# Column statistics of both graph norms taken from turned tiles of h during attention

**Profile.** The page is one execution under the profiler, slowest core; times in us unless marked ns, Lnnn a source line. Parts: engine busy times, 40 slices in busy tenths (PEclk is TensorE's granted clock), DMA queues, the critical chain, the costliest instruction groups (busy, mean ns, idle before and its releaser), DMA issues. The chain is left out here.

```text
span 960.9 us, 20931 instructions
## 1 busy us (share of the span) xinstructions
PE 767.5 (80%) x8224; PEld 701.6 (73%) x8224; DVE 654.5 (68%) x1492; ACT 474.9 (49%) x946; POOL 32.9 (3%) x30
## 2 busy tenths in 40 slices
PE   3777889859975977998997399988774999883498
PEld 2555666639974977998997298887663888873498
DVE  5887999973336555334446789998386999876732
ACT  1899989850012012112113488987345988851200
POOL 1000000000002000000000000000030000005000
PEclk8897999979987997999997589999856999996699
DMA  2200000008930000000002000000001599839101
GB/s 72 62 10 11 9 5 2 1 12 312 415 142 1 2 1 1 2 1 1 2 1 103 31 16 15 19 2 1 5 1 31 119 191 197 174 57 248 28 22 31
DMA packets 95541, 56.58 MB, mean 59 GB/s; under 512 B 88216, under 2 KB 89674, under 8 KB 95048
## 3 DMA queue, kind: packets, MB, share of 16 engines
q1 hardware_dynamic: 94238, 53.04, 20.1%
q10 hardware_dynamic: 1194, 2.06, 0.7%
HBM read 9.65 MB, written 24.97 MB: 36 GB/s over the span
## 5 line engine op out<-in xcount | busy, mean ns | idle before, releaser
L598 PE MATMUL banks<-y_sb,adjacency 128*128 128x192 f16 (+1 forms) x2500 | 226.1, 251 | 30.3 <-DVE y_sb L637 30.3
L598 PEld LDWEIGHTS banks<-y_sb,adjacency 128*128 128x128 f16 x2500 | 219.1, 100 | 31.8 <-DVE y_sb L637 30.8
L428 PE MATMUL counts<-hot_code,hot_row 128*128 128x100 f16 (+3 forms) x1568 | 123.4, 222 | 35.4 <-ACT hot_code L521 18.3
L428 PEld LDWEIGHTS counts<-hot_code,hot_row 128*128 128x128 f16 x1568 | 96.6, 103 | 74.2 <-DVE hot_code L338 29.5
L1638 PE MATMUL banks<-loose,y_sb 128*128 128x194 f16 x540 | 100.2, 250 | 0.0
L1637 PE MATMUL banks<-x_sb,gat_masks 128*128 128x194 f16 x420 | 78.8, 251 | 25.8 <-DVE gat_masks L1566 16.0
L338 DVE TENSOR_TENSOR hot_code<-codes_iota,unpacked 128x600 f16<-128x600 f16 x196 | 96.8, 554 | 0.0
L620 DVE TENSOR_REDUCE h_sb<-banks 128x96 f32<-128x192 f32 x75 | 26.7, 356 | 102.3 <-PE banks L598 65.3
L535 ACT ACTIVATE adjacency<-counts 128x800 f16<-128x800 f32 x98 | 81.1, 827 | 10.4 <-PE counts L428 10.4
L1637 PE MATMUL banks<-x_sb,y_sb 128*128 128x194 f16 x400 | 74.9, 249 | 12.6 <-DVE h_sb L1566 8.7
L1610 ACT ACTIVATE gat_masks<-y_sb,node_scalars 128x640 bf16<-128x640 f32 x84 | 68.1, 825 | 29.8 <-PE banks L1638 17.9
(11 more groups left out here) (225 smaller groups left out, 1315.3 us busy)
## 6 DMA issues: line engine op xcount, KB each, us to landing
kept_adj<-adjacency SPq DMA_DIRECT2D x5, 4000.0 KB, 32.1
y_sb<-a_dst_rows SPq DMA_DIRECT2D x10, 320.0 KB, 3.4
window_keys<-edge_keys SPq DMA_DIRECT2D x184, 5.0 KB
kept_x<-x_sb SPq DMA_DIRECT2D x1, 1200.0 KB, 4.3
residual<-h_sb SPq DMA_DIRECT2D x5, 240.0 KB, 2.2
loose<-residual SPq DMA_DIRECT2D x1, 1200.0 KB, 9.7
x_sb<-kept_x SPq DMA_DIRECT2D x1, 1200.0 KB, 12.1
out_x<-x_sb SPq DMA_DIRECT2D x4, 240.0 KB
```

Source lines behind the costliest of these rows:

```text
L428: last = nc.tensor.matmul(counts[:, 2 * (p % HELD) + i, start:end], hot_row[:, q % 2, b * QUAD + w, :], hot_codes(q % 2, b)[:, w, start - ...
L598: return nc.tensor.matmul(k.ps[:, j % G, 0:cols], k.ADJ[:, i, j * P:(j + 1) * P], k.Y[:, i, 0:cols], start=i == 0, stop=i == NT - 1)
```

**Starting point.**

| what | us |
| --- | --- |
| time, median of 3 runs | 964.14 (964.03 to 964.93) |
| profiled execution | 962.88 |
| its span | 960.9 |
| first norm and second preparation, up to the flag | 681.5 to 727.3 |
| second norm, up to the first matmul of the last sum | 862.2 to 902.7 |
| residual (loose), kept x: issue to landing | 9.7, 12.1 |
| five transposing loads of the last adjacency chunk, issuing | 25.9 |
| one DVE pass over a group (128x480), alone | 0.65, the next begins 0.57 later |
| the same beside GpSimd's pass | 1.65 |
| one step of the last attention chunk | 0.98 |
| TensorE's granted clock, 640 to 680, 698 to 725, 725 to 830, 905 to 961 | 1.00, 0.50, 0.93, 0.99 |

**Computes.**

```python
def _graph_norm(x, weight, bias, mean_scale):
    mean = jnp.mean(x, axis=0)
    xc = x - mean_scale * mean
    var = jnp.mean(xc * xc, axis=0)
    return weight * xc * jax.lax.rsqrt(var + EPS_GN) + bias
...
residual = x
h = _gat_conv(x, src, dst, W1, att_src1, att_dst1, b1, N)
h = _leaky(_graph_norm(h, gn_weight, gn_bias, gn_mean_scale), NEG_SLOPE_ACT)
h = _gat_conv(h, src, dst, W2, att_src2, att_dst2, b2, N)
h = _graph_norm(h, gn_weight, gn_bias, gn_mean_scale)
return _leaky(h + residual, NEG_SLOPE_ACT)
```

**Modification.** While the last chunk of each attention runs, PE turns the finished tiles of h into banks of PSUM, and DVE takes `bn_stats` of them, 512 nodes at a time. After attention the mean and variance are columns of one number per feature, on 96 partitions. In the first norm ACT applies scale and offset as it copies the turned tiles from PSUM, and DVE applies the leaky slope; the turning in `prepare_attention` goes. In the second norm a matmul with two diagonals makes rows of scale and offset, and DVE does all passes that DVE and GpSimd shared. Two of the five transposing loads of the fourth adjacency chunk are issued after attention. The branch with exact maxima gets the same statistics (left out here).

```diff
+        def leaky(g):
+            dve.wait_ge(s.copied, g + 1)
+            nc.vector.scalar_tensor_tensor(out=HT[:, g % 2, :], in0=HT[:, g % 2, :], scalar=0.01, in1=HT[:, g % 2, :],
+                                           op0=ALU.mult, op1=ALU.max).then_inc(s.leaked, 1)
+
+        if not first:
+            leaky(0)
+            leaky(1)
         for g in range(NG):
...
+            if g + 2 < NG and not first:
+                leaky(g + 2)
...
+        def normalised(g, out, function, scale, shift):
+            at = g * G
+            while at < (g + 1) * G:
+                n = min((g + 1) * G - at, G + CHUNK * BANKS - NT - at) if at < G + CHUNK * BANKS - NT else (g + 1) * G - at
+                a, z = turned_at(at, n)
+                last = nc.scalar.activation(out[:, (at - g * G) * P:(at - g * G + n) * P], flat(k.ps[0:C, :, :])[:, a:z],
+                                            function, scale=scale, bias=shift)
+                at += n
+            return last
+
         for g in range(NG):
-            act.wait_ge(s.turned, g + 1)
+            if first:
+                act.wait_ge(s.turned, g + 1)
+            elif g == 0:
+                act.wait_ge(k.affine, 1)
             if g >= 2:
 
                 act.wait_ge(s.product, g - 1)
-            nc.scalar.activation(HT[:, g % 2, :], turned_banks(g), ACT.Copy).then_inc(s.copied, 1)
+            if first:
+                nc.scalar.activation(HT[:, g % 2, :], turned_banks(g), ACT.Copy).then_inc(s.copied, 1)
+            else:
+                normalised(g, HT[:, g % 2, :], ACT.Identity, k.scale, k.shift).then_inc(s.copied, 1)
+            if g == 1 and not first:
+                act.preload_act_table(ACT.Exp)
...
-            pe.wait_ge(s.copied, g + 1)
+            pe.wait_ge(s.copied if first else s.leaked, g + 1)
             if g >= 2:
...
-            if g < NG:
+            if g < NG and first:
                 turn(g)
...
+TURN_FROM, MEASURE_AT, MEASURED_EARLY = 10, (18, 22), 2
+
+
+HELD_BACK = 3
+
+
+def turn_chunk(k, d, sp, m, first=0, end=NG):
+
+    for a in range(first, end):
         sp.dma_start(k.ADJ[:, a * G:(a + 1) * G, m * G * P:(m + 1) * G * P],
                      d.kept_adj[a * G * P:(a + 1) * G * P, m * G * P:(m + 1) * G * P], transpose=True).then_inc(k.adj_turned[m], 16)
 
 
+def turned_at(t, n=1):
+
+    at = (NT - G + t) * P % (BANKS * 512)
+    return at, at + n * P
+
+
+def turn_tiles(nc, k, pe, tiles_turned, first, end):
+
+    for t in range(first, end):
+        a, z = turned_at(t)
+        last = nc.tensor.transpose(flat(k.ps[0:C, :, :])[:, a:z], k.H[:, t, :], k.ident[:, :])
+        if t % CHUNK == CHUNK - 1 or t == NT - 1:
+            last.then_inc(tiles_turned, 1)
+
+
+def measure(nc, k, dve, tiles_turned, measured, n):
+
+    nodes = min(CHUNK * P, N - n * CHUNK * P)
+    at = turned_at(n * CHUNK)[0]
+    dve.wait_ge(tiles_turned, n + 1)
+    dve.bn_stats(k.column_stats[:, n, :], flat(k.ps[0:C, :, :])[:, at:at + nodes]).then_inc(measured, 1)
...
-                turn_chunk(k, d, sp, NG - 2)
+                turn_chunk(k, d, sp, NG - 2, 0, HELD_BACK)
...
+                if ch == NG - 1 and i in MEASURE_AT:
+                    measure(nc, k, dve, t.tiles_turned, t.measured, MEASURE_AT.index(i))
             for q in range(G):
                 add(NG - 1, q)
             write(NG - 1)
+            for n in range(MEASURED_EARLY, NC + 1):
+                measure(nc, k, dve, t.tiles_turned, t.measured, n)
             dve.wait_ge(t.h_written, NG)
 
...
                 for i in range(AHEAD, end):
                     use(ch, i, range(G))
+                    if ch == NG - 1 and i >= TURN_FROM:
+                        if i == TURN_FROM:
+                            pe.wait_ge(t.h_written, NG - 1)
+                        turn_tiles(nc, k, pe, t.tiles_turned, i - TURN_FROM, i - TURN_FROM + 1)
                 for q in range(G):
                     for i in range(end, NT):
                         use(ch, i, [q])
-            pe.wait_ge(t.h_written, NG - 1)
+            for n in range(NC // 2, NC - 1):
+                pe.wait_ge(t.both_out, (NG - 1) * G + n - NC // 2 + 1)
+                turn_tiles(nc, k, pe, t.tiles_turned, n * CHUNK, (n + 1) * CHUNK)
+            pe.wait_ge(t.h_written, NG)
+            turn_tiles(nc, k, pe, t.tiles_turned, (NC - 1) * CHUNK, NT)
...
+            for to, of in zip((k.mscale, k.gat_bias, k.norm_weight, k.norm_beta), (d.gn_mean_scale, b, d.gn_weight, d.gn_bias)):
+                sp.dma_start(to, of.rearrange("(f a) -> f a", a=1)).then_inc(t.vectors, 16)
...
-            sums = k.ps[:, 5, 0:C]
-            for i in range((NG - 1) * G):
-                nc.tensor.matmul(sums, k.ones[:, :], k.H[:, i, :], start=i == 0, stop=False)
...
+    mean, var, offset, unit, scale, shift, dev, less = (k.columns[:, n:n + 1] for n in range(4, 12))
+    diagonals = k.spare[0:C, 0:2 * C].rearrange("p (a f) -> p a f", a=2)
+    rows = k.ps[:, FIRST_BANK, 0:2 * C]
+
+    k.affine, k.scale, k.shift, k.y_ready = s.affine, scale, shift, s.y_ready
...
-        load_rows(sp, [(weight, d.gn_weight), (beta, d.gn_bias)], s.vectors)
         if last:
             sp.dma_start(R[:, :, :], d.residual).then_inc(s.back, 16)
             sp.dma_start(k.X, d.kept_x).then_inc(s.x_back, 16)
-            turn_chunk(k, d, sp, NG - 1)
+            for m in range(NG - 2, NG):
+                turn_chunk(k, d, sp, m, HELD_BACK if m == NG - 2 else 0)
...
     @block.vector
     def _(dve):
         chain = Chain(dve, s.chain)
-        chain(nc.vector.scalar_tensor_tensor(out=shift[:, :], in0=k.mscale, scalar=-1.0, in1=k.gat_bias, op0=ALU.add, op1=ALU.mult))
-        dve.wait_ge(s.sums_ready, 1)
-        chain(nc.vector.scalar_tensor_tensor(out=mean[:, :], in0=sums, scalar=1.0 / N, in1=k.mscale, op0=ALU.mult, op1=ALU.mult))
-        chain(dve.tensor_tensor(mean[:, :], mean[:, :], shift[:, :], ALU.add))
-        for g in range(NG):
-            dve.tensor_tensor(tiles(k.H, g), tiles(k.H, g), down(mean[:, :], G), ALU.subtract).then_inc(s.centred_h, 1)
-        dve.wait_ge(s.squares_ready, 1)
-        dve.tensor_scalar(scale[:, :], squares, 1.0 / N, GN_EPS, ALU.mult, ALU.add).then_inc(s.var_h, 1)
+        chain.later(dve.tensor_scalar(unit, k.mscale, -1.0, None, ALU.mult))
+        chain(dve.tensor_scalar(less, k.mscale, -1.0, 1.0, ALU.mult, ALU.add))
+        chain.later(dve.tensor_tensor(less, less, k.gat_bias, ALU.mult))
+        chain(dve.bn_aggr(k.columns[:, 4:6], k.column_stats.rearrange("p n e -> p (n e)")))
+        chain.later(nc.vector.scalar_tensor_tensor(out=offset, in0=mean, scalar=unit, in1=less, op0=ALU.mult, op1=ALU.add))
+        chain(dve.tensor_scalar(var, var, GN_EPS, None, ALU.add))
+        chain(dve.tensor_tensor(mean, mean, offset, ALU.add))
+        nc.vector.scalar_tensor_tensor(out=var, in0=mean, scalar=mean, in1=var, op0=ALU.mult, op1=ALU.add).then_inc(s.var_h, 1)
         dve.wait_ge(s.dev_h, 1)
-        chain(dve.reciprocal(scale[:, :], dev[:, :]))
-        dve.wait_ge(s.vectors, 2 * 16)
-        chain(dve.tensor_tensor(scale[:, :], scale[:, :], weight[:, :], ALU.mult))
-        if last:
-            dve.wait_ge(s.shifted, 1)
+        chain(dve.reciprocal(scale, dev))
+        chain(dve.tensor_tensor(scale, scale, k.norm_weight, ALU.mult))
+        nc.vector.scalar_tensor_tensor(out=shift, in0=offset, scalar=scale, in1=k.norm_beta, op0=ALU.mult,
+                                       op1=ALU.add).then_inc(s.affine, 1)
+        if not last:
+            return
+        dve.wait_ge(s.affine, 1)
+        for a, column in enumerate((scale, shift)):
+            dve.tensor_scalar(diagonals[:, a, :], k.ident[0:C, 0:C], column, None, ALU.mult).then_inc(s.diagonals, 1)
+        dve.wait_ge(s.rows, 1)
 
         def step(n, g):
 
             H = tiles(k.H, g)
             if n == 0:
-                dve.tensor_tensor(H, H, down(scale[:, :], G), ALU.mult).then_inc(s.first, 1)
-            elif n == 1 and last:
+                dve.tensor_tensor(H, H, down(rows[:, 0:C], G), ALU.mult).then_inc(s.first, 1)
+            elif n == 1:
+                if g == 0:
+                    dve.wait_ge(s.back, 16)
+                dve.tensor_tensor(tiles(R, g), tiles(R, g), down(rows[:, C:2 * C], G), ALU.add).then_inc(s.raised, 1)
+            elif n == 2:
                 dve.wait_ge(s.first, g + 1)
+                dve.wait_ge(s.raised, g + 1)
                 dve.tensor_tensor(H, H, tiles(R, g), ALU.add).then_inc(s.second, 1)
-            elif n == 2:
+            elif n == 3:
                 dve.wait_ge(s.second, g + 1)
                 nc.vector.scalar_tensor_tensor(out=H, in0=H, scalar=0.01, in1=H, op0=ALU.mult, op1=ALU.max).then_inc(s.third, 1)
             elif n == 4:
+                if g == 0:
+                    dve.wait_ge(s.x_back, 16)
+                dve.wait_ge(s.third, g + 1)
+                dve.tensor_tensor(tiles(k.X, g), tiles(k.X, g), H, ALU.add).then_inc(s.fourth, 1)
+            elif n == 5:
 
```

(98 more changed lines are left out.)

**Forecast.** In both norms nothing overlapped the statistics: DVE passes over h, fifty column-sum matmuls and hand-overs to POOL set the end. Norm 1's 13 plus norm 2's 4.2 less attention's 3.6 gave 13.6 us saved: 950.5 us, range 945 to 956.

**Outcome.** Run time went down by 2.2%.

The changed kernel takes 943.18 us (median of 4 runs, 941.39 to 944.32) against 964.12 before; the ratio is 0.9779, 95% interval 0.9762 to 0.9797. That is 20.9 us less.

A forecast was written before the change was run, and what follows sets the result against it.

The forecast's parts named there:

- The statistics in norm 1: Norm 1 after the change: statistics are eight small DVE operations and a square root, about 2.9 us.
- Scaling on the turned tiles, and the preparation: Norm 1 and preparation: second eviction at about 10.5 us instead of 27.2; 13.6 us left after DVE's paybacks.
- The residual in norm 2: Norm 2: DVE's second pass needs the reloaded residual, used at 872.7 before and expected at 872.4.
- a term of 4.2 us: Norm 2's gain: DVE's passes end at 889 against 893.1 before.
- The passes after the residual, and the transposes: Norm 2: 29 passes at 0.57 us; seven adjacency transposes at 5.2 us each finish by about 902, before their turn.
- The price in attention: Both attentions: turning tiles and two statistics passes cost 1.8 us for each attention, 3.6 together.
- The last sum at 54.0 us: After norm 2: the last product keeps its 54.0 us, not delayed by the remaining adjacency transposes.
- the way to a slower kernel: Attention: turned tiles break the rhythm, each of 24 costs about 0.98 us; 970 us; chance of slower 0.04.

**Why the range missed the time, and where the 21 us came from.**

The main cause of the gain is the column statistics. Before, norm 1 had its scale 14.1 us after the stage's start and norm 2 made its first pass with it 15.9 us after: centring, squares, and fifty matmuls with ones, 9 us, for more than 7 of which DVE waited. After, they stand at 2.3 and 3.9 us, as the sums are made from tiles turned while attention runs. That is 11.8 and 12.0 us. These are the rows of the kernel before, norm 1 and then norm 2; the stages start at 681.53 and 862.19:

```profile
685.07 8.83 PE L693 MATMUL banks<-y_sb,ones 128*128 128x96 f32 x50 [2.05 <-ACT y_sb L1808]
693.94 0.26 DVE L1765 TENSOR_SCALAR norm_scale<-banks 128x96 f32<-128x96 f32 x1 [7.29 <-PE banks L693]
695.33 0.26 DVE L1769 TENSOR_TENSOR norm_scale<-norm_scale,y_sb 128x96 f32<-128x96 f32 x1
695.63 2.80 DVE L1777 TENSOR_TENSOR h_sb<-h_sb,norm_scale 128x480 f32<-128x480 f32 x3
...
862.19 0.26 DVE L1758 SCALAR_TENSOR_TENSOR y_sb<-y_sb 128x96 f32<-128x96 f32 x1 [2.28 <-PEq L1299]
865.72 8.95 PE L693 MATMUL banks<-y_sb,ones 128*128 128x96 f32 x50 [2.04 <-ACT y_sb L1808]
874.71 0.26 DVE L1765 TENSOR_SCALAR norm_scale<-banks 128x96 f32<-128x96 f32 x1 [7.41 <-PE banks L693]
876.11 1.99 DVE L1769 TENSOR_TENSOR norm_scale<-norm_scale,y_sb 128x96 f32<-128x96 f32 x1
878.13 1.23 DVE L1777 TENSOR_TENSOR h_sb<-h_sb,norm_scale 128x480 f32<-128x480 f32 x2
```

Of norm 2's 12.0 us, 1.7 were GpSimd's doing: the pass that finishes the scale took 1.99 us where the same pass in norm 1 took 0.26, and it ended just after GpSimd's one long pass over the residual (872.74 to 877.98). For norm 2 the cause is shown by a run: with statistics work of the old kind added again ahead of the new, the first pass came 15.8 us into the stage, the stage took 42.5 us instead of 30.9 and the kernel 953.5 instead of 943.2. For norm 1 it is shown by what stays when the rest is undone: with scaling and turning as before, and the new statistics kept, the stage took 34.0 us, still 11.6 less than before the change.

**The statistics in norm 1: right.** The forecast put eight small operations and a square root at 2.9 us. There are eleven, eight ahead of the root and three behind it, and with it they took 2.3.

**Scaling on the turned tiles, and the preparation: right in kind, 2.4 us too careful.** The forecast had 13.6 us saved up to the flag and the trace has 16.0. The second time that DVE empties the product's banks (its second eviction) came 9.5 us into the stage, not 10.5, and from it to the flag DVE took 20.1 us, not 21.4: the two extra leaky passes (DVE's pass for the leaky slope) are there, and so are the waits for ACT's copy (0.88 us each), but idle time of before (1.2 us at one eviction alone) went too. With scaling and turning as before the kernel took 947.3 us.

**The residual in norm 2: the step that failed.** The prediction took the 9.7 us from issue to landing as the load's own length, and made DVE wait for it until 10.2 us into the stage. It landed at 5.3 us. Before, two rows of 96 values, each spread over 128 partitions, were ahead of it in the queue; the change turned them into columns loaded before attention. With two such rows put ahead again, the load took 8.0 us, DVE stood idle 3.8 us for it until 8.9 us into the stage, and the stage went from 30.9 to 34.5 us (946.0 us in all). So a term of 4.2 us measured 9.6. Of the 5.4 us between, the rows account for 3.6, one pass fewer behind the residual (28, not 29) for 0.6, and 1.3 us of a still later landing are not explained: with the rows ahead the load took 8.0 us in the changed kernel and 9.7 before. The two adjacency transposes held back had nothing to do with it: without holding them the load took 5.3 us, and 8.1 with the rows ahead.

**The passes after the residual, and the transposes: right.** The twenty-eight passes of DVE from 857.65 to 873.62 are 0.57 us each, as forecast. No transpose delayed the last sum: the seven loads had been issued by 882.0, in 28.9 us and not the 36 that seven at the forecast's 5.2 make, and TensorE waited for none of them. Norm 2's account: 12.0 us from the earlier scale, 2.4 given back since DVE now makes thirty passes (17.4 us) where twenty beside GpSimd took 15.0.

**The price in attention: right in sum.** 3.6 us in the last chunks and 0.5 for a later start of norm 1, 4.1 together, stand against 1.6 and 2.2 us in the trace, 3.8. The start after the last write of h came 0.6 us later in norm 1 and 0.5 in norm 2, so the steps cost 1.0 and 1.7 us where 1.8 was forecast for each. The turned tiles did not break the rhythm of steps; the way to a slower kernel did not occur.

**The last sum at 54.0 us: 1.0 us off.** It took 55.1. TensorE's granted clock was 0.50 (the lower of its two levels, 1.2 GHz) for the first 3.4 us of the sum before (902.7 to 906.1) and for the first 5.5 after (883.2 to 888.7), then 1.00 in both. That is 2.1 us more at half the pace, which costs about 1.0 us. TensorE had stood idle for 28 and 27 us ahead of the sum; before that it had run the fifty matmuls with ones in the one kernel, and two matmuls in the other. With statistics work of the old kind added again it stayed at 0.50 for 4.1 us. Why the clock rose later is not shown.

Stretch by stretch the forecast left out 5.4 us in norm 2, 2.4 in norm 1, 0.8 between flag and attention 2 and 0.3 in attention, less 1.1 from the last sum to the end: 7.8. Between the medians, 950.5 and 943.2, it is 7.3; the difference is within the spread of executions (941.4 to 944.3). What made the 0.8 us is not shown; in the other traces with the change it is 0.4 to 0.9.

Leaving GpSimd out of the add of x brought nothing measurable. With GpSimd adding x again the kernel took 941.5 us and the stage 30.3 instead of 30.9: five passes leave DVE (2.8 us), three of its other passes take 1.30 us instead of 0.65, one takes 0.82, and DVE waits 0.19 at the end. In that trace a DVE pass begun at 862.99 beside GpSimd's (862.58 to 863.77) ended 0.52 us after it, while one that read PSUM ran at its usual 0.64. GpSimd's long pass over the residual, which held DVE for 1.7 us before, was put back in no run. The Trainium skill ("SBUF — State Buffer", section "SBUF: two separate sides") says that DVE, in an operation with two SBUF inputs, and a GpSimd operation that reads SBUF take a shared port pair as an exclusive lock for a whole instruction, and whichever starts first has it; by that rule the trace agrees, with its 1.30 us.

**What to carry to other kernels.**

A statistic that must be whole before anything can use it is cheapest when its parts are taken while the stage before still runs: here about 3.8 us more of attention took 24 us from the two waits for the scale, 1.7 of which were GpSimd's. A transfer's time from issue to landing belongs to its queue as much as to its bytes; before using it as a bound, look at what was issued just ahead, and whether the change removes that. Moving a pass between DVE and GpSimd is worth the pass less what the other engine is held up, and the rows of every pass beside it show that: of GpSimd's five here three held DVE for 0.65 us, one for 0.17 and one hardly.

**What the runs showed that was not expected.**

Two transfers of 48 KB in small pieces, issued ahead of one of 1200 KB, moved its landing by more than their bytes would: from 5.3 to 8.9 us after the stage's start. Beneath is the DMA view of 862 to 870 us in the kernel before, in 40 slices of 0.2 us: after the rows' issue at 862.2 nothing moves until 863.0, for the next 3.6 us the queue moves 13 to 38 GB/s, then up to 547.

```profile
GB/s 0 0 0 0 0 13 33 37 27 38 27 21 23 19 15 21 13 23 23 13 17 13 13 223 163 398 298 296 547 432 480 336 528 288 480 528 336 480 432 528
```

`bn_stats` of 512 nodes by 96 features from PSUM took 0.69 us by itself (five in a row 2.60, with one of 53 nodes among them) and its aggregation over seven parts 0.33. Turning five tiles took 0.75 us at a granted clock of 1.00, and 1.30 at 0.50.
